# Self-attention: every fourth bias term of step 0's second tile goes to ScalarE and VectorE, in a sum of its own

## The edit

For terms 3, 7, ..., 31 of step 0, ScalarE's relu covers both tiles. VectorE multiplies tile 1 of it by the slope and adds it to a sum of its own, `fourths`, which lies in the room of the other step's second tile. That sum is added to step 0's by one more pair of transfers, after term 30's; step 0 then has 25 additions by DMA where it had 32. ScalarE's relu of such a term n waits for the transfers of term n-2, whose buffer it writes; VectorE's product no longer waits where term n-2 went another way. The first operation that writes the room of `fourths` for step 1 (`begin_sum`) waits until the last pair has landed.

```diff
--- before.py
+++ after.py
@@ -88,7 +88,11 @@
 
 BY_DMA = 1
 CHAINED = HID + 1
-CHAINED_FIRST = HID
+
+
+BY_VECTOR = range(3, HID, 4)
+MADE_FIRST = HID - len(BY_VECTOR)
+CHAINED_FIRST = MADE_FIRST + 1
 CHUNKS = B * SG
 assert 2 * CHUNKS == L * PAIRS
 LINE_PAIR = 3
@@ -191,6 +195,7 @@
 
         (made, coef_set, begun, x_back, wo_zero) = sems("made", "coef_set", "begun", "x_back", "wo_zero")
         added = sems("added0", "added1")
+        fourth_done = sem("fourth_done")
         (multiplied, product_copied, product_st) = sems("multiplied", "product_copied", "product_st")
         wqk_ld = sems("wqk_ld0", "wqk_ld1")
         (six, six_copied, seven, seven_copied) = sems("six", "six_copied", "seven", "seven_copied")
@@ -243,6 +248,7 @@
         qm = flatV[:, 0:2048].rearrange("p (i a b) -> p i a b", i=2, a=GH)
         s_sa = prob[:, :, 0:1536].rearrange("p i (a b) -> p i a b", a=GH)
         pT_sa = sums[:, 1, 0, 0:1536].rearrange("p (a b) -> p a b", a=GH)
+        fourths = sums[:, 1, BY_DMA]
         nm_sa = sb("nm_sa", [P, 2, 2, GH])
         rs_sa = sb("rs_sa", [P, 2, 2, GH])
         ri_sa = sb("ri_sa", [P, 2, GH])
@@ -293,6 +299,10 @@
 
         def tiles_done(name):
             return range(4) if name[1] == "0" else range(4, DONE)
+
+        def made_until(n):
+
+            return n - len([i for i in BY_VECTOR if i < n])
 
         def item(i):
 
@@ -354,7 +364,7 @@
                     load_ctxT(s + 1)
                 elif p == 4 and s < STEPS - 2:
 
-                    sp.wait_ge(made, HID * (s + 1) + 1)
+                    sp.wait_ge(made, MADE_FIRST + s * HID + 1)
                     sp.wait_ge(relu_done, HID * (s + 1))
                     sp.dma_start(dist[:, s % 2], f_tiles[(s + 2) % B]).then_inc(dist_ld, 16)
                 elif p == 1 and s < STEPS - 2:
@@ -453,10 +463,13 @@
                     b, i = divmod(n, 2 * SG)
                     if b == B - 1 and i == 2:
                         root(B - 1, FT)
-                    pool.wait_ge(made, n + 1)
-                    add(n, 0, relu[:, n % 2, BY_DMA])
+                    if n not in BY_VECTOR:
+                        pool.wait_ge(made, made_until(n) + 1)
+                        add(made_until(n), 0, relu[:, n % 2, BY_DMA])
                     if b < B - 1 and i == 2 * SG - 1:
                         root(b, FT)
+                pool.wait_ge(fourth_done, 1)
+                add(MADE_FIRST, 0, fourths)
 
             def pair(s, p, G):
                 if p == 1:
@@ -471,7 +484,7 @@
                         pool.wait_ge(begun, s + 1)
                         pool.wait_ge(nmask_done, s + 2)
                         add(CHAINED_FIRST + s * CHAINED, (s + 1) % 2, maskb)
-                    pool.wait_ge(made, (s + 1) * HID + u + 1)
+                    pool.wait_ge(made, MADE_FIRST + s * HID + u + 1)
                     add(CHAINED_FIRST + s * CHAINED + u + 1, (s + 1) % 2, relu[:, u % 2, BY_DMA])
 
             sa_terms()
@@ -845,6 +858,12 @@
                                    accum_out=rs_sa[:, g % 2, a, h:h + 1])
                     last.then_inc(sa_exp, 1)
 
+            def sa_relu(n, buf):
+                if n in BY_VECTOR:
+                    for i in range(2):
+                        act.wait_ge(added[i], 16 * (made_until(n - 2) + 1))
+                bias_relu(n, buf, dist[:, 0], slice(0, FT if n in BY_VECTOR else 1))
+
             def sa_batch(b, more):
                 for g in range(SG):
                     group = b * SG + g
@@ -866,11 +885,11 @@
                         ).then_inc(product_copied, 1)
                     last = g == SG - 1 and not more
                     if not last:
-                        bias_relu(2 * (group + 1), 0, dist[:, 0], slice(0, 1))
+                        sa_relu(2 * (group + 1), 0)
                     if g == SG - 1 and more:
                         sa_exps(b + 1, 0)
                     if not last:
-                        bias_relu(2 * (group + 1) + 1, 1, dist[:, 0], slice(0, 1))
+                        sa_relu(2 * (group + 1) + 1, 1)
 
             def unit_exp(s, u, k, parity):
                 n = s * UNITS + u
@@ -1093,9 +1112,19 @@
                 sa_mask_queries(1)
 
             def sa_term(n):
-                if n >= 2:
+                if n in BY_VECTOR:
+                    if n == BY_VECTOR[0]:
+                        last = v.tensor_scalar(fourths, relu[:, n % 2, BY_DMA], slope[:, at(n)], None, ALU.mult)
+                    else:
+                        last = v.scalar_tensor_tensor(out=fourths, in0=relu[:, n % 2, BY_DMA], scalar=slope[:, at(n)],
+                                                      in1=fourths, op0=ALU.mult, op1=ALU.add)
+                    if n == BY_VECTOR[-1]:
+                        last.then_inc(fourth_done, 1)
+                    return
+
+                if n >= 2 and n - 2 not in BY_VECTOR:
                     for i in range(2):
-                        dve.wait_ge(added[i], 16 * (n - 1))
+                        dve.wait_ge(added[i], 16 * (made_until(n - 2) + 1))
                 make_term(n, n % 2, dist[:, 0])
 
             def sa_batch(b, more):
@@ -1286,6 +1315,9 @@
                         invert_sums(G - 1)
                     if p == 0 and k == 0 and more:
                         dve.wait_ge(dist_ld, 16 * (s + 2))
+                        if s == 0:
+                            for i in range(2):
+                                dve.wait_ge(added[i], 16 * CHAINED_FIRST)
                         begin_sum(s + 1, slot)
                         dve.wait_ge(nmask_done, s + 2)
                     if p == 0 and k == 3:
```

## The computation

```python
hbias = jax.nn.relu(dist[..., None] @ Wth + bth)      # 32 hidden units
qs_bias = (hbias @ Wto + bto)[..., 0]                 # a sum of 32 terms, [b, 256, 1601]
logits = jnp.einsum('btnh,bfnh->bnft', k, q)
logits = logits + bias + qs_bias[:, None]
w = jax.nn.softmax(logits, axis=-1)
```

## Baseline

| | before |
|---|---|
| profiled execution, its own time | 3739.84 us |
| span of its trace | 3738.0 us |
| TensorE (PE) busy | 3618.4 us, 97% |
| VectorE (DVE) busy | 3235.8 us, 87% |
| ScalarE (ACT) busy | 2842.7 us, 76% |
| 0 to 60 us: PE, DVE, ACT busy | 26.15, 36.24, 21.28 us; granted clock 0.74 |
| 160 to 180 us: PE, DVE, ACT busy | 18.36, 17.44, 17.67 us; granted clock 0.83 |
| 240 to 260 us: PE, DVE, ACT busy | 15.57, 15.95, 7.08 us; granted clock 0.90 |
| 280 to 300 us: PE, DVE, ACT busy | 20.00, 19.28, 15.22 us; granted clock 1.00 |
| adding transfers (`sums<-relu`), issue to landing | medians 5.6 us (400.5 KB), 4.2 us (400.0 KB) |

### Profiler output for the unedited kernel

How to read it: one execution, slowest core, us unless ns; L and a number is a source line. 1 busy time by engine, 2 the same in 40 slices (tenths; PEclk the granted TensorE clock), 3 DMA queues, 4 the chain that set the end, 5 groups by cost and what they waited for, 6 DMA issues and landing times. The chain is left out here.

```text
span 3738.0 us, 80918 instructions
## 1 busy us (share of the span) xinstructions
PE 3618.4 (97%) x32334; PEld 3362.3 (90%) x32334; DVE 3235.8 (87%) x5405; ACT 2842.7 (76%) x4496; POOL 1016.8 (27%) x1129
## 2 busy tenths in 40 slices
PE   5889999999999999999999999999999999999998
PEld 4779999999999999999999999999999999999975
DVE  6889899898898989989888989989889989987547
ACT  4668878788787878787787878878777877877543
POOL 1332222223222323322222222223222232221004
PEclk7789999999999999999999999999999999999999
DMA  7888878878777878888787887878777877874100
GB/s 184 170 165 170 153 146 167 152 153 161 155 150 158 158 152 161 154 157 158 155 151 154 159 153 154 163 152 160 155 151 155 162 153 153 156 131 96 40 14 6
DMA packets 236215, 541.67 MB, mean 145 GB/s; under 512 B 27841, under 2 KB 89793, under 8 KB 235841
## 3 DMA queue, kind: packets, MB, share of 16 engines
q0 software_dynamic: 151776, 432.06, 64.1%
q1 hardware_dynamic: 84064, 104.44, 9.3%
HBM read 99.15 MB, written 5.24 MB: 28 GB/s over the span
## 5 line engine op out<-in xcount | busy, mean ns | idle before, releaser
L448 POOL DMA_DIRECT2D sums<-relu x1024 | 906.7, 933 | 2367.3 <-DVE relu L1012 1558.7
L890 ACT ACTIVATE probT<-banks 128x512 f32<-128x512 f32 (+1 forms) x2048 | 938.5, 515 | 635.5 <-PE banks L494 635.0
L670 PE MATMUL banks<-ctxT,qk_sb 128*128 128x400 f32 (+1 forms) x6144 | 1250.3, 352 | 3.8 <-DVE nmA L1240 3.1
L670 PEld LDWEIGHTS banks<-ctxT,qk_sb 128*128 128x128 f32 x6144 | 1090.8, 189 | 8.3 <-DVE nmA L1240 4.1
L494 PE MATMUL banks<-ident,prob 128*128 128x128 f32 (+1 forms) x6848 | 959.2, 279 | 17.3 <-ACT probT L890 4.6
L1007 DVE SCALAR_TENSOR_TENSOR sums<-relu,slope,sums 128x1601 f32<-128x1601 f32 x497 | 933.2, 1878 | 0.0
L879 ACT ACTIVATE prob<-prob,nm 128x1601 f32<-128x1601 f32 x512 | 840.3, 1641 | 78.5 <-DVE nm L1240 75.7
L494 PEld LDWEIGHTS banks<-ident,prob 128*128 128x128 f32 (+1 forms) x6848 | 788.8, 142 | 117.2 <-issue 46.8
L1240 DVE CUSTOM_DVE_ANT_0 prob<-banks,sums 128x1200 f32<-128x1200 f32 x512 | 719.8, 1406 | 201.0 <-PE banks L670 113.5
L836 ACT ACTIVATE relu<-dist,neg_knot 128x1601 f32<-128x1601 f32 x512 | 840.8, 1643 | 42.7 <-DVE sums L1007 32.1
L705 PE MATMUL banks<-probT,value 128*64 128x128 f32 (+1 forms) x13312 | 783.6, 274 | 17.6 <-DVE xcur L1197 17.4
(11 more groups left out here) (158 smaller groups left out, 1980.9 us busy)
## 6 DMA issues: line engine op xcount, KB each, us to landing
sums<-relu POOLq DMA_DIRECT2D x512, 400.5 KB, 5.6
sums<-relu POOLq DMA_DIRECT2D x512, 400.0 KB, 4.2
dist<-in_fside SPq DMA_DIRECT2D x16, 1601.0 KB, 9.6
wpair<-products SPq DMA_DIRECT2D x128, 128.0 KB, 2.7
maskb<-in_mask SPq DMA_DIRECT2D x16, 800.5 KB, 6.3
ctxT_in<-in_ctxT SPq DMA_DIRECT2D x16, 800.5 KB, 6.0
wpair<-in_wv SPq DMA_DIRECT2D x128, 64.0 KB, 3.4
wo<-in_wo SPq DMA_DIRECT2D x256, 32.0 KB, 3.1
```

Of the source, the lines that this page charges most:

```text
L448: nc.gpsimd.dma_start(sums[:, parity, BY_DMA, lo:hi], buf[:, lo:hi], accum_op=ALU.add).then_inc(added[i], 16)
L670: last = mat(psum[:, 3 * c + i, 0:z - a], qk_sb[:, parity, qp, k % 2, (k // 2) * P:(k // 2 + 1) * P].bitcast(F32R), ctxT[:, s % 2, cp, a:z ...
L890: last = fun(probT[0:m, (u - 1) % 2, ts[0]:ts[-1] + 1, :], psum[0:m, 4 + g % 2, 0:len(ts) * P].rearrange("p (t q) -> p t q", q=P), ACT.Copy)
```

## Measured

Run time went up by 2.7%.

| | before | after |
|---|---|---|
| median | 3739.92 us (4 runs) | 3841.54 us (4 runs, 3841.48 to 3842.89) |
| ratio, 95% interval | | 1.0273 [1.0256, 1.0291]: slower |
| span of the trace | 3738.0 us | 3839.7 us |
| TensorE, VectorE, ScalarE busy | 3618.4, 3235.8, 2842.7 us | 3633.7, 3242.4, 2854.4 us |
| TensorE, VectorE busy, first 400 us | 332.29, 332.33 us | 248.13, 248.56 us |

A forecast was written before the change was run, and what follows sets the result against it. VectorE sets the self-attention stage's pace, TensorE bounds the rest. Stalls of 44 us over four batches, plus 5.5 us sums and 3 us begin_sum, less 10 us absorbed, were summed to about plus 41 us: 3781 us, range 3758 to 3800.

The forecast's parts named there:

- the stage's loss would pass to the end almost in full: Self-attention stage, roughly the first 250 us: the rest is bound by TensorE, so its loss is added almost in full.
- ScalarE's wait would be the large cost: ScalarE's order, self-attention stage: relus waiting for transfers that read their buffer cost about 11 us per batch, 44 us for four.
- few of VectorE's waits on the transfers would stay: VectorE, self-attention stage: of 12.1 us of waits on the chain of adding transfers, most of those at 181.90 and its like vanish.
- the first relu with a wait in each batch of eight terms: Term 3's relu would start near 169.0 and end near 172.2, while VectorE wants it at 166.91: 5.3 us of stall.
- the second one (term 7, 15, 23, 31): Term 7's relu: outputs about 14 us after the product ends, wanted 5.7 us after; net of 2.8 us, 5.6 us.
- VectorE's waits on TensorE would absorb 10 us: Self-attention stage: VectorE's waits on TensorE may take up 10 us of the added time.
- The terms as written: The forecast's sum: 44 us of stalls, 5.5 us of sums, some 3 us for begin_sum, 10 us absorbed; given as plus 41.
- VectorE's longer sums: VectorE: seven of eight fourth terms become a sum of 1.89 us in place of a 1.11 us product, some 5.5 us.
- the wait of `begin_sum` for the late addition: Start of step 1: the late addition of the separate sum holds begin_sum some 3 us.
- The way to the faster side: Fewer chained transfers land before ScalarE asks; 12 us of waits go for 5.5 us of sums: 3733 us; faster, chance 0.05.

## Afterwards

### Why the prediction was right in its direction and wrong in its size

The main cause of the measured 101.6 us is the new wait in ScalarE's in-order stream. Its relu of every fourth term writes a buffer that the transfers of the term before the last still read, so it stood 89.7 us in eight waits, and the copies of the turned probabilities stood behind it. With that relu in a buffer of its own, and so with no wait, but all other work of the change kept, the kernel took 3750.8 us against 3841.5; with the wait alone added to the kernel before, 3823.3 us against 3740; with the tile 1 part of that relu and its wait put one group later, behind the copies, 3751.1 us.

- That the stage's loss would pass to the end almost in full: right. `begin_sum` starts 101.8 us later and the kernel ends 101.6 us later.
- That ScalarE's wait would be the large cost, and that few of VectorE's waits on the transfers would stay: right. The latter fell from 12.5 to 2.5 us.
- That the first relu with a wait in each batch of eight terms (term 3, 11, 19, 27) stalls VectorE 5.3 us: of the right size for term 11, 5.03 us, but 12.4 us for all four where 21.2 were counted. The step failed in stopping there. The same delay went on through the copies to TensorE: at term 11 VectorE then waited 4.27 us for the group's outputs and 3.47 us for the next group's scores, 12.8 us in all. Over the four batches this kind of stall took 43.8 us.
- That the second one (term 7, 15, 23, 31) gives VectorE its outputs 14 us after it made the term before the last, 8.4 us later than it wanted them: here the failed term of the sum was TensorE's part, set at 1 us. For term 15 the transfers landed 9.4 us after that term was made (8.5 predicted), relu and copies took 4.5 us (4.7 predicted), and TensorE 6.4 us: before the outputs it makes eight weight products, and both ran at the granted clock 0.50. The whole was 20.4 us, 6.0 of them covered by VectorE's own work, and the stall 14.4 us. Four of these took 57.6 us where 33.6 were counted. The size could be read before the change: the same matmuls took 6.5 us in the very stretch that the prediction was worked out from (182.25 to 188.72 us, at 0.54), and 3.5 us where TensorE was at 1.00.
- That VectorE's waits on TensorE would absorb 10 us: wrong, and of the wrong sign. VectorE's waits for TensorE are no slack of its own here; they grow when TensorE's input is late, by 88 us in all. These three steps make some 57 of the 61 us that the forecast was short.
- The terms as written add up to 42.5 us, not 41; this changes nothing.
- VectorE's longer sums, 5.4 us against 5.5, and the wait of `begin_sum` for the late addition, 4.5 against 3 us: near enough to matter little.
- The way to the faster side, transfers landing before ScalarE asks, did not happen: each of the eight waits was real. Even with no such wait the kernel is 10 us slower than before, so the 10.0 us saved on transfers did not pay for the sums, the late addition and the longer waits for outputs. How those 10 us divide was not separated by a run.

### What to carry to other kernels

A new wait costs by what stands behind it in that engine's order, not by what the waiting instruction is worth: follow the next instructions of the engine to whoever needs them, and on to the engine that sets the pace, before giving the wait a price. If a buffer is shared with a transfer in flight, give the new writer a buffer of its own or issue it after the engine has served the others; here either gave back 90 of 102 us. And when a stall reaches TensorE, look in the trace for what its next work costs at the lower clock: here the eight groups of matmuls behind the waits took 51.5 us, and 32.2 us before the change.

### What was not expected of the hardware

TensorE's clock fell inside a single stall: after its last matmuls, which began at 160.96, the granted clock was 0.50 from 168 to 172 us, and it stayed at 0.50 for the following 6.5 us of dense work (176.8 to 183.3), which cost 2.9 us more than the same matmuls at 156.27. The groups of matmuls behind all eight of ScalarE's waits took 6.4 us each; before the change only one of these eight did, and that one had 0.54. Over the first 400 us the granted clock fell from 0.85 to 0.71. And a relu over both tiles as one instruction of 3202 elements took 2.96 us, where two of 1601 in a row took 3.15 us in the kernel with the wait alone.
